# Two-layer graph attention: ScalarE moves the last turned item of each chunk whole, VectorE moves second halves of the other five

### What does this kernel compute?

```python
def layer(x, bias, Wq, Wk, Wv, bv, Wo, bo):       # bias: adj + adj in layer 0, adj in layer 1
    q = (x @ Wq.T).reshape(b, n, 12, 32); k = (x @ Wk.T).reshape(b, n, 12, 32)
    v = (x @ Wv.T + bv).reshape(b, n, 12, 32)
    scores = einsum('bqhd,bkhd->bhqk', q, k) * 384 ** -0.5 + bias[:, None]
    p = softmax(scores, axis=-1)
    return einsum('bhqk,bkhd->bqhd', p, v).reshape(b, n, 384) @ Wo.T + bo
x = layernorm(x + layer(x, ...))                  # twice, 8 graphs each: 16 frames
```

### Which lines change?

ScalarE now moves item 7 of each chunk whole, 1024 columns in one instruction over both banks of `ps_turn`, once its second half is turned; for items 2 to 6 it still moves the first half. VectorE moves the second halves of items 2 to 6 only and does nothing for item 7. TensorE's turn waits by who moved the item before it: after a whole one, both of its halves wait for ScalarE's count. VectorE waits for the weighted sum's count ahead of each of its moves rather than of every second one, as a release from the same place in the ring. The two lags get names (both 2, as before), and `part_buf` and an `off` are the same values written otherwise.

```diff
+WHOLE = (7,)
+HALVED_ITEMS = TURN_ITEMS - len(WHOLE)
+HALVED_OF_FRAME = CHUNKS * HALVED_ITEMS
+def is_whole(n):
+    return n % CHUNK in WHOLE
+def halved_of(n):
+    return HALVED_ITEMS * (n // CHUNK) + sum(1 for col in range(BLOCK_ITEMS, n % CHUNK) if col not in WHOLE)
...
             def turn_probs(fr, n, off):
                 m = TURNS_OF_FRAME * off + turn_of(n)
                 pe.wait_ge(probs_ready, fr.count(ITEMS, ITEMS * off + n + 1))
-                for half, (moved, turned) in enumerate(((moved_a, turned_a), (moved_b, turned_b))):
-
-                    wait(pe, moved, fr.count(TURNS_OF_FRAME, m))
+                prev, back = before(n, 1 if n % CHUNK > BLOCK_ITEMS else BLOCK_ITEMS + 1)
+                for half, turned in enumerate((turned_a, turned_b)):
+
+                    if half == 0 or is_whole(prev):
+                        wait(pe, moved_a, fr.count(TURNS_OF_FRAME, m))
+                    else:
+                        wait(pe, moved_b, fr.count(HALVED_OF_FRAME, HALVED_OF_FRAME * (off + back) + halved_of(prev) + 1))
...
-                    pe.wait_ge(moved_b, fr.count(TURNS_OF_FRAME, TURNS_OF_FRAME * off + TURN_ITEMS * (c + 1)))
+                    pe.wait_ge(moved_b, fr.count(HALVED_OF_FRAME, HALVED_OF_FRAME * off + HALVED_ITEMS * (c + 1)))
...
             def move_turned(fr, n, off):                     # ScalarE
-                act.wait_ge(turned_a, fr.count(TURNS_OF_FRAME, TURNS_OF_FRAME * off + turn_of(n) + 1))
+                m = TURNS_OF_FRAME * off + turn_of(n)
+                halves = 2 if is_whole(n) else 1
+                act.wait_ge((turned_a, turned_b)[halves - 1], fr.count(TURNS_OF_FRAME, m + 1))
...
-                nc.scalar.activation(probs_turned[:, turn_of(n) % PT_RING, 0:TILES // 2, :],
-                                     ps_turn[:, 0, :].rearrange("p (k q) -> p k q", q=P), ACT.Copy)\
+                nc.scalar.activation(probs_turned[:, turn_of(n) % PT_RING, 0:halves * TILES // 2, :],
+                                     ps_turn[:, 0:halves, :].rearrange("p b (k q) -> p (b k) q", q=P), ACT.Copy)\
                     .then_inc(moved_a, 1)
...
             def move_turned(fr, n, off):                     # VectorE
-                dve.wait_ge(turned_b, fr.count(TURNS_OF_FRAME, TURNS_OF_FRAME * off + turn_of(n) + 1))
-                if turn_of(n) % 2 == 0:
-
-                    wait(dve, pv_ready, fr.count(CHUNKS, CHUNKS * off + (turn_of(n) - PT_RING) // TURN_ITEMS + 1))
+                m = TURNS_OF_FRAME * off + turn_of(n)
+                dve.wait_ge(turned_b, fr.count(TURNS_OF_FRAME, m + 1))
+                wait(dve, pv_ready, fr.count(CHUNKS, (m - PT_RING) // TURN_ITEMS + 1))
...
-                    item, off = before(n, 2)
-                    if fr.has(off) and (fr.cur or off == -1):
-                        if is_block(item):
-                            turn_blocks(fr, item, off)
-                        else:
-                            move_turned(fr, item, off)
+                    item, off = before(n, TURN_LAG)
+                    if not (is_block(item) or is_whole(item)) and fr.has(off) and (fr.cur or off == -1):
+                        move_turned(fr, item, off)
+                    item, off = before(n, BLOCK_LAG)
+                    if is_block(item) and fr.has(off) and (fr.cur or off == -1):
+                        turn_blocks(fr, item, off)
```

More of the change, by code:

```diff
@@ L22 @@
 RING = 3
+TURN_LAG = 2
+BLOCK_LAG = 2
 EPS = 1e-5
@@ L38 @@
 BLOCKS_OF_FRAME = CHUNKS * BLOCK_ITEMS
+WHOLE = (7,)
+HALVED_ITEMS = TURN_ITEMS - len(WHOLE)
+HALVED_OF_FRAME = CHUNKS * HALVED_ITEMS
 QUADRANTS = P // HEAD
 QUADRANT_KEYS = TOKENS // QUADRANTS
-SLOT_SHUFFLE = BLOCK_ITEMS + 2
+SLOT_SHUFFLE = BLOCK_ITEMS + BLOCK_LAG
 SHUFFLE_TARGETS = {0: (0,), 1: (1,), 2: (2,), 3: (3,)}
@@ L196, in turn_of, with part_buf @@
     return TURN_ITEMS * (n // CHUNK) + n % CHUNK - BLOCK_ITEMS
+def is_whole(n):
+    return n % CHUNK in WHOLE
+def halved_of(n):
+    return HALVED_ITEMS * (n // CHUNK) + sum(1 for col in range(BLOCK_ITEMS, n % CHUNK) if col not in WHOLE)
+def part_buf(index):
+    return index % 4 // 2
 def before(n, lag):
@@ L314, in stack_dmas @@
             g, j = divmod(index, 4)
-            buf = j // 2
+            buf = part_buf(index)
             wait(eng, lo_ready, fr.projection(index, off))
@@ L335, in split_lo @@
         def split_lo(eng, fr, index, off):
-            buf = index % 4 // 2
+            buf = part_buf(index)
             eng.wait_ge(hi_ready, fr.projection(index, off))
@@ L411, in frame @@
                             elif g == 1:
-                                sp_wait(fr, shared_filled, fr.turn("P", 3, 1))
+                                sp_wait(fr, shared_filled, fr.turn("P", 3, off))
                             elif fr.cur:
@@ L636, in move_projected @@
                 scale = 1.0 if j < 2 else consts[:, (fr.odd + off) % 2, 1:2]
-                nc.scalar.activation(part_lo[:, j // 2, :], ps_shared[:], ACT.Identity, scale=scale)\
+                nc.scalar.activation(part_lo[:, part_buf(index), :], ps_shared[:], ACT.Identity, scale=scale)\
                     .then_inc(shared_drained, 1)
             def split_hi(fr, index, off):
-                buf = index % 4 // 2
+                buf = part_buf(index)
                 act.wait_ge(shared_drained, fr.turn("P", index, off))
@@ L670, in move_turned @@
             def move_turned(fr, n, off):
-                act.wait_ge(turned_a, fr.count(TURNS_OF_FRAME, TURNS_OF_FRAME * off + turn_of(n) + 1))
+                m = TURNS_OF_FRAME * off + turn_of(n)
+                halves = 2 if is_whole(n) else 1
+                act.wait_ge((turned_a, turned_b)[halves - 1], fr.count(TURNS_OF_FRAME, m + 1))
                 if turn_of(n) % 2 == 0:
-                    wait(act, pv_ready, fr.count(CHUNKS, CHUNKS * off + (turn_of(n) - PT_RING) // TURN_ITEMS + 1))
-                nc.scalar.activation(probs_turned[:, turn_of(n) % PT_RING, 0:TILES // 2, :],
-                                     ps_turn[:, 0, :].rearrange("p (k q) -> p k q", q=P), ACT.Copy)\
+                    wait(act, pv_ready, fr.count(CHUNKS, (m - PT_RING) // TURN_ITEMS + 1))
+                nc.scalar.activation(probs_turned[:, turn_of(n) % PT_RING, 0:halves * TILES // 2, :],
+                                     ps_turn[:, 0:halves, :].rearrange("p b (k q) -> p (b k) q", q=P), ACT.Copy)\
                     .then_inc(moved_a, 1)
```

### What did one profiled run look like?

The page is one execution under the profiler, slowest core; times in us unless marked ns, Lnnn a source line. Parts: engine busy times, 40 slices in busy tenths (PEclk is TensorE's granted clock), DMA queues, the critical chain, the costliest instruction groups (busy, mean ns, idle before and its releaser), DMA issues.

```text
span 3994.3 us, 91833 instructions
## 1 busy us (share of the span) xinstructions
PE 3797.9 (95%) x28032; PEld 2384.3 (60%) x28032; DVE 3444.9 (86%) x5636; ACT 2772.5 (69%) x4929; POOL 2375.5 (59%) x4945
## 2 busy tenths in 40 slices
PE   6999999999999999999999999999999999999997
PEld 3666666666566665666656666666655666666654
DVE  3898888989898898988988889888888988988896
ACT  3776767767676675767767677676776867767674
POOL 2565656656566665656656666555665656656565
PEclk8999999999999999999999999999999999999999
DMA  5565656646466464655646556465564656646552
GB/s 148 140 171 123 166 142 167 180 114 175 130 160 172 125 175 124 163 160 140 173 120 165 158 138 178 117 169 151 152 168 115 171 141 165 176 120 171 138 136 72
DMA packets 366752, 596.11 MB, mean 149 GB/s; under 512 B 110352, under 2 KB 196496, under 8 KB 366224
## 3 DMA queue, kind: packets, MB, share of 16 engines
q1 hardware_dynamic: 259216, 362.07, 34.0%
q0 software_dynamic: 107008, 227.75, 22.8%
HBM read 161.56 MB, written 25.17 MB: 47 GB/s over the span
## 4 chain that ended last, share of the span: by engine, by line
PE 57%; DVE 13%; issue 13%; POOL 9%; DMA 5%; ACT 2%; DVEq 1%; SPq 1%; POOLq 0%; ACTq 0%
PE ps_turn L561 17%; PE ps_scores L548 10%; PE ps_out L588 9%; PE ps_shared L491 8%; PE ps_shared L511 6%; DVE probs_blocks L758 6%; POOL blocks_moved L357 6%; DMA blocks_moved<-probs_blocks 4%; PE ps_shared L523 4%; DVE probs L726 3%; DVE probs_turned L749 2%; PE ps_out L532 1%; ACT probs L666 1%; DVE neg_max L726 1%; SPq L333 1%
## 5 line engine op out<-in xcount | busy, mean ns | idle before, releaser
L666 ACT ACTIVATE probs<-probs,neg_max 128x1024 f32<-128x1024 f32 x1536 | 1764.2, 1149 | 692.9 <-DVE neg_max L726 683.7
L726 DVE CUSTOM_DVE_ANT_0 probs<-ps_scores,adj_sb,factors 128x1024 f32<-128x1024 f32 x1536 | 1966.1, 1280 | 170.5 <-PE ps_scores L548 81.5
L357 POOL DMA_DIRECT2D blocks_moved<-probs_blocks x3072 | 1534.2, 507 | 360.1 <-DVE probs_blocks L758 329.9
L561 PEld LDWEIGHTS ps_turn<-ident,probs 128*128 128x128 f32 x9216 | 1034.2, 141 | 514.8 <-issue 300.3
L561 PE MATMUL ps_turn<-ident,probs 128*128 128x128 f32 x9216 | 1263.0, 277 | 72.7 <-DVE probs_turned L749 62.4
L548 PE MATMUL ps_scores<-k_stack,q_stack 128*128 128x512 f32 x3072 | 1236.7, 484 | 30.4 <-issue 12.1
L675 ACT ACTIVATE probs_turned<-ps_turn 128x512 f32<-128x512 f32 x1152 | 679.9, 590 | 370.3 <-PE ps_turn L561 362.1
L749 DVE COPY probs_turned<-ps_turn 128x512 f32<-128x512 f32 x1152 | 788.4, 684 | 151.9 <-PE ps_turn L561 138.5
L588 PE MATMUL ps_out<-blocks_moved,values 128*32 128x256 f32 x3072 | 808.8, 386 | 41.4 <-DMA blocks_moved<-probs_blocks 40.7
L588 PE MATMUL ps_out<-probs_turned,values 128*32 128x256 f32 x9216 | 820.6, 387 | 0.0
L548 PEld LDWEIGHTS ps_scores<-k_stack,q_stack 128*128 128x128 f32 x3072 | 507.3, 191 | 280.3 <-issue 164.6
(11 more groups left out here) (43 smaller groups left out, 2062.5 us busy)
## 6 DMA issues: line engine op xcount, KB each, us to landing
blocks_moved<-probs_blocks POOLq DMA_DIRECT2D x3072, 64.0 KB, 2.6
adj_sb<-in_adj SPq DMA_DIRECT2D x64, 1024.0 KB, 5.5
k_stack<-part_hi SPq DMA_DIRECT2D x768, 64.0 KB, 3.3
k_stack<-part_lo SPq DMA_DIRECT2D x768, 64.0 KB, 3.2
q_stack<-part_hi SPq DMA_DIRECT2D x760, 64.0 KB, 2.3
q_stack<-part_lo SPq DMA_DIRECT2D x760, 64.0 KB, 2.0
out<-res POOLq DMA_DIRECT2D x126, 192.0 KB, 2.9
x_in<-out SPq DMA_DIRECT2D x66, 192.0 KB, 5.0
```

What stands on the lines that cost most here:

```text
L357: eng.dma_start(blocks_moved[HEAD * b:HEAD * (b + 1), c % 2, a, :, :], probs_blocks[HEAD * a:HEAD * (a + 1), b, :, :])\
L561: last = nc.tensor.transpose(ps_turn[:, half, P * k:P * (k + 1)], probs[:, n % RING, HALF * half + P * k:HALF * half + P * (k + 1)], ident[:])
L666: nc.scalar.activation(probs[:, n % RING, :], probs[:, n % RING, :], ACT.Exp, bias=neg_max[:, c % 2, col:col + 1], scale=-1.0, accum_out=r ...
L726: nc.vector.tensor_tensor_reduce(out=probs[:, n % RING, :], in0=ps_scores[:, n % 2, :], in1=adj_sb[:, qt, :], scale=consts[:, fr.odd, 0:1] ...
```

### How long did it take before?

| | |
|---|---|
| median of 3 runs | 3994.44 us (3993.01 to 3998.42) |
| the profiled execution | 3995.96 us, span 3994.3 us, granted clock 0.992 |
| TensorE (PE) busy | 3797.9 us, 95% |
| VectorE (DVE) busy | 3444.9 us, 86% |
| ScalarE (ACT) busy | 2772.5 us, 69% |
| GpSimd (POOL) busy | 2375.5 us, 59% |
| chain that ended last | PE 57%, DVE 13%, issue 13%, POOL 9%, DMA 5%, ACT 2% |

### What was expected?

TensorE was taken to carry most of the chain of waits, with VectorE holding it where the change acts. About a third of the gain, 44 us, was kept: 3994 - 44 = 3950 us, range 3905 to 3992 us.

### Faster or slower?

About level: a run takes 0.24% less time than it did.

| | before | after |
|---|---|---|
| median, 12 runs of each side by side | 3995.59 us | 3985.89 us |
| ratio, 95% interval | | 0.9976 (0.9967 to 0.9985) |
| VectorE busy | 3444.9 us | 3328.4 us |
| ScalarE busy | 2772.5 us | 2851.1 us |
| TensorE busy | 3797.9 us | 3784.2 us |

The change is faster, by 0.24% or 9.7 us: less than a quarter of the 44 us that were forecast. The time lies at the upper end of the range given, 3905 to 3992 us. The profiled execution took 3988.79 us, its span 3987.0 us.

The account below looks back on a forecast made before the run.

Parts of the forecast that it names:

- so this copy stands in the way: VectorE's 0.64 us copy of a chunk's last item delays the next bias add, whose scores are ready; 123 us over 192 chunks.
- The third that was kept as gain: Of VectorE's earlier stretches, about a third, 44 us, survives losses where TensorE limits and where the chain returns to it.
- ScalarE's cost: ScalarE's move of the last item grows from 0.590 to about 1.15 us, 107 us in all.
- most of it would be covered: ScalarE's 1.15 us idle before the third item's exponential takes up most of the longer move's delay.
- TensorE wouldn't wait for the longer move itself: TensorE's next turn comes two slots later, so ScalarE's longer move doesn't hold it up.
- The slower side that the prediction named: TensorE waits for delayed exponentials and shared bank in most chunks; half of 107 us added, nothing gained: 4045 us, chance 0.13.
- a remainder: Where ScalarE also empties the shared bank, some of the longer move's delay remains; no separate size given.
- VectorE holds the path in a stretch of a chunk: In the chunk shown, the chain runs through VectorE's bias adds and two block transposes, from 2014.88 to 2022.28 us.
- the 95% that the prediction leaned on: TensorE is busy 95% of the span, so much of the gain is lost when the chain returns to it.

### Why was the prediction wrong?

**The main cause.** The copy that was taken from VectorE lay in a wait for TensorE. VectorE makes the copy of a chunk's last item, item 7, between the bias adds of items 1 and 2 of the next chunk. There it can't go on before TensorE has made the scores of item 2, which TensorE does behind its turn of item 7; in a usual chunk it starts them 1.26 us after the bias add of item 1 began, in both kernels. With the copy the bias add of item 2 came 0.93 us after that start, and without it 1.00 us: the copy had delayed nothing. VectorE now waits in its place: its wait for scores rose from 81.5 to 204.8 us, and the 123.3 us more are 95% of the 129.5 us of copies removed. In eleven of the twelve chunks of a frame the step from one bias add to the next didn't shorten (2.20 us before, 2.26 us after in the usual chunk), and the kernel gained 0.24%.

**The step that failed: "so this copy stands in the way", taken for 192 chunks.** The prediction read one chunk, at 2013 us, where the scores were made at about 2013.4 us and the bias add began at 2014.88 us. That is the first chunk of a frame, where VectorE also takes the statistics of a row tile behind the copy, 0.55 and 0.18 us. There alone the reading holds: the time from the bias add of item 1 to that of item 2 fell from 3.14 to 2.28 us. The copy's 0.64 us were then counted 192 times, 123 us, instead of 16 times. A second chunk from the middle of a frame would have shown the copy hidden: in chunk 8 of frame 7 the scores ended at 1929.88 us and the bias add began at 1930.10 us, and with VectorE idle it still takes 0.29 us from the one to the other.

**The third that was kept as gain,** after what TensorE would take back, was too large for the same reason. What was lost wasn't a share of each chunk's gain; eleven chunks of twelve had none. 44 us were forecast, which is a third of the 131 us of copies (of the 123 us it would be 41), and 9.7 us measured.

**ScalarE's cost** was sized at 107 us and is 83 us (1.023 us for the whole move, where 1.15 us were estimated). That most of it would be covered was right: with ScalarE's longer move, and a filler of equal length on VectorE in the copy's place, the kernel took 0.9997 (0.9987 to 1.0007) of the time before. That TensorE wouldn't wait for the longer move itself was right as well: its waits for ScalarE's moves are 4.1 us before and 4.0 us after. The slower side that the prediction named, 4045 us, didn't come. It had TensorE waiting in most chunks for the exponentials and for ScalarE to empty the shared bank. TensorE's wait for the exponentials is 0.7 us before and 0.6 us after; that for the bank, at the turning of x, did rise from 6.0 to 18.2 us, so a remainder is there, as the prediction said, but far from 107 us.

**The other explanation, that a real gain was eaten by ScalarE,** is refuted: with VectorE's copy gone and ScalarE's move left short, so that half of item 7 is moved by nobody, the kernel took 3978.4 us, 0.9959 (0.9945 to 0.9973) of the time before, and VectorE waited 203.7 us for scores just the same.

**Nor is TensorE the limit everywhere.** The prediction was right that VectorE holds the path in a stretch of a chunk, through the two block transposes; the usual chunk looked at shows it as the first one does. But that stretch begins with the bias add of item 2, when its scores come, and it ends with the copy of item 2, the first turned item, for which TensorE waits in the middle of its next turn. The copy of item 7 lies ahead of that stretch; the copy of item 2 is in it. The same trade made at item 2 took 3941.4 us, a ratio of 0.9866 (0.9849 to 0.9882): 53 us for the same 0.69 us of VectorE's work per chunk. TensorE's waits for VectorE's copies fell from 62.4 to 14.8 us, and those for ScalarE's moves rose from 4.1 to 25.2 us.

By the Trainium skill, "Perfetto Trace Analysis", section "Identifying the Most-Contended Engine", matmul busy share is no good measure of how close a kernel is to its peak. The trace agrees: with the trade at item 2 the same 28032 matmuls are busy for 3765.1 us, and 3797.9 us before, at a granted clock of 0.992 both times, so the 95% that the prediction leaned on held time that went away.

**What stays open** is where the 9.7 us come from in full. That they are close to 16 times 0.64 us is luck: in the two traces the 16 first chunks together are only 0.3 us shorter. Of the 7.3 us between the spans of the two profiled executions 3.4 us lie behind the last bias add, where ScalarE, VectorE and TensorE finish the last chunk. That part goes with the relief in all six traces: behind the last bias add lie 39.5 to 40.3 us in the four kernels in which VectorE has a copy or a filler for item 7, and 36.8 and 37.2 us in the two in which it has nothing, the change and the run with ScalarE's move left short. Half of it is the last weighted sum, 5.35 us before and 3.66 us after, as told below. What becomes of the gain inside the frames is not settled with one trace of each, nor whether ScalarE's longer move costs some of the 7 us between these last two.

### What carries over to other kernels?

Work that is taken from an engine counts only if that engine's next instruction, or another engine, was waiting for that work: look at the instruction behind it and at when its other inputs are there, in more than one stretch, and in an ordinary one rather than at a border of the loop. If the inputs come just when the work ends, the work is hidden, and its time comes back as a wait, 95% of it here. To choose among equal pieces of work, take the one at whose end another engine stands idle; here that was worth 53 us against 10 us.

### What did the runs show of the hardware?

With ScalarE's longer move, two fillers were put in the place of VectorE's copy of item 7. A subtraction of two SBUF operands, 0.69 us alone, took 1.56 to 1.73 us in the 31 places where GpSimd had started a subtraction in SBUF 0.09 to 0.26 us before it, and ended 0.55 us after GpSimd's; GpSimd's first guard instruction, which follows, rose from 50.0 to 80.0 us in all 192. Statistics of the same 512 columns, with one input, started as close behind GpSimd's subtraction in 31 places and never took more than 0.695 us; the kernel took 4012.8 us with the one and 3994.7 us with the other. The Trainium skill, "SBUF — State Buffer", section "Who interferes with whom", says that a VectorE instruction with two SBUF inputs contends with a GpSimd instruction that reads SBUF, and that one with a single input outside the two-port modes doesn't; by its section "Summary: rules for kernel authors" the second of two that contend waits until the first is done. The traces agree on all three.

The 64 matmuls of the last weighted sum took 5.35 us at a mean granted clock of 0.68 before, and 3.66 us at 1.00 after (windows: us, busy time of each engine with instructions, clock, DMA share, GB/s):

```profile
3959.92:3965.27 5.35, 5.35 (x65) 3.33 (x66) 0.48 (x1) 0.00 (x0) 1.96 (x3) 0.68 0.22 74
```

```profile
3955.18:3958.84 3.66, 3.66 (x65) 2.43 (x66) 0.48 (x1) 0.00 (x0) 2.65 (x5) 1.00 0.14 47
```

TensorE had stood idle for 2.79 us before it in the first case and for 1.88 us in the second, waiting for the moved blocks. In the first case the clock stood at 0.50 from 3961 to 3963 us, which is 1.2 GHz, the lower of its two levels; in the second case it fell only after this sum. The other four traces go the same way: 3.66 us at 1.00 after 1.73 us of idle time with the copy gone and ScalarE's move left short, and 4.96, 5.16 and 5.35 us at 0.73, 0.70 and 0.68 after 2.19, 2.00 and 2.01 us in the two runs with a filler and in the trade at item 2.
